# Layer 1 feed-forward with the tokens stationary: gate and up products turned round, then transposed

## The chip, the cores and the metric

The kernel runs on the 8 cores of one Trainium2 chip, each core with one batch element of the same program and no exchange between cores. The time of a run is the device time, in microseconds (us), of the slowest core. The profile is one execution, taken by the hardware profiler, and its rows below are of the slowest core, core 0. The engines are PE (TensorE: matmuls; its weight loads have a row of their own, PEld), DVE (VectorE), ACT (ScalarE), POOL (GpSimd) and SP (which issues the DMAs here).

## The reference, cut to what matters

Four layers run one after the other on 100 tokens of 256 features: a media cross-attention with a feed-forward (layer 0), a layer of two "experts" with self-attention, cross-attention and a gated feed-forward (layer 1), and two memory layers (2 and 3). The change is in the last step of layer 1:

```python
mi = rms_norm(hidden_states, ln_post_attn_w)          # [100, 256]
v_out = jax.nn.silu(mi @ v_gate) * (mi @ v_up) @ v_down   # 256 -> 688 -> 256
l_out = jax.nn.silu(mi @ l_gate) * (mi @ l_up) @ l_down
hidden_states = hidden_states + jnp.where(vm, v_out, l_out)   # vm: which expert a token has
```

A token has one expert, so the kernel multiplies its features by the mask of each expert (`vm` and `lm`, one of them 1 and the other 0) and adds the products of both.

## The kernel before

Everything is written out by hand: for each engine there is one instruction stream in order, and semaphores (`wait_ge`, `then_inc`) order the streams. Activations lie feature-major: features on the 128 partitions (2 chunks of 128, `C = 2`), the 100 tokens along the free axis. All of it is float32; PE does one such matmul in two passes, and each pass has a weight load and a matmul record in the trace.

Around the change the order is this.

1. PE multiplies the context by `wcd` (L806); DVE adds it to `x` in `residual` (L1209).
2. DVE makes the operands `xe` (`operands`, four instructions at L1188): `x` times the norm's weight times `vm` or `lm`. They are not yet divided by the norm. Meanwhile ACT squares `x` (L940), and PE sums the squares over the features in `var(4)` (L407), which spreads the mean to all 128 partitions. ACT takes the root (L943), DVE the reciprocal (L1193), and two products give it masked per expert (L1463, L1464).
3. `keep_warm` (L455) are matmuls whose result nobody reads, two of them on either side of `var(4)`.
4. `gu_batch(i)` makes gate and up: the 688 hidden features are 6 tiles of 128 (the last has 48 rows), in batches of 3, 2 and 1 tiles (`GU`). For each tile and each of gate and up, `dense` (L431) accumulates 4 matmuls (2 experts by 2 chunks), the weight tile stationary and the 100 tokens moving. That is 48 matmuls, 96 records.
5. For each batch DVE scales the gate by the norm (L1475), ACT takes silu in place (L1121), DVE scales up by the two masked norms (L1478, twice) and multiplies by silu (L1482, twice). The result `hexp` has one copy for each expert.
6. `down_batch` (L830) multiplies `hexp` by `wdown`, 24 matmuls (48 records), into two banks; `residual` adds them to `x` (L1209). Layer 2 starts from that `x` (L431 with `wmem`).

The weights `wgu` and `wdown` are loaded by SP long before. ACT loads an activation table (L924) each time it goes to another kind of function; `table(...)` places these loads. Layers 2 and 3 have the other pattern of interest: their scores have the tokens stationary (L868), their probabilities are transposed by PE (L884), and `token_sums` (L414) gives a mean of squares per token as a column, one number on each of 100 partitions, whose root and reciprocal (L946, L1197) are 100x1.

Of the kernel before, what the change touches and what calls it, by code (L numbers as in the profile page):

```python
# [77 lines left out]

GU = [[0, 1, 2], [3, 4], [5]]
VEC = {n: k for k, n in enumerate(  # L80
# [3 lines left out]
VAR_BANK = [1, 1, 1, 1, 7, 4, 4]  # L84
TOKEN_COL = {2: 0, 5: 1, 6: 2}
PARTS = [(0, 2, 0), (2, 4, 0), (4, 8, 1), (8, 12, 2)]


def build_layers(nc, ins, out):
    ctx = ExitStack()  # L90
    with ctx:
        def sb(name, shape, dt=FP32):
            return ctx.enter_context(nc.sbuf_tensor(name, shape, dt))
# [11 lines left out]
        wo_mean = sb("wo_mean", [P, M0])  # L105
        rtok = sb("rtok", [P, 3])
        lm = sb("lm", [P, S])
# [99 lines left out]

        gsilu = flat[:, 0:600].rearrange("p (m t) -> p m t", m=FC1)
        hexp = flat[:, 1200:2400].rearrange("p (e m t) -> p e m t", e=2, m=FC1)
# [43 lines left out]
        sa_made, fold_mm, fold_ok = sem("sa_made"), sem("fold_mm"), sem("fold_ok")  # L253
        gu_silu, gu_h, gu_v = sem("gu_silu"), sem("gu_h"), sem("gu_v")

# [140 lines left out]
        def _(pe):  # L396
# [411 lines left out]
            keep_warm(2, 5)  # L808
            var(4)
            keep_warm(2, 5)  # L810
            pe.wait_ge(xe_l, 3)
            pe.wait_ge(load["gu"], 64)

            def gu_batch(i):
                for g in range(2):
                    for m in GU[i]:
                        rows = min(P, FF1 - m * P)
                        k = (m - GU[i][0]) * S
                        last = dense(ps[0:rows, 2 * i + g, k:k + S],
                                     [(wgu[:, g, e, c, m * P:m * P + rows], xe[:, e, c, :])  # L820
                                      for e in range(2) for c in range(C)])
                    last.then_inc(mm["gu"], 1)

            def down_batch(i):
                pe.wait_ge(gu_v, i + 1)
                for c in GU[i]:
                    rows = min(P, FF1 - c * P)
                    for m in range(C):
                        for e in range(2):
                            last = pe.matmul(ps[:, 6 + m, 0:S], wdown[0:rows, e, c, m * P:(m + 1) * P],  # L830
                                             hexp[0:rows, e, c, :], start=c == 0 and e == 0,
                                             stop=c == FC1 - 1 and e == 1)
                return last

            for i in range(len(GU)):
                gu_batch(i)
            pe.wait_ge(load["down"], 64)
            for i in range(len(GU)):
                last = down_batch(i)
            last.then_inc(mm["dn"], 1)  # L840
# [78 lines left out]
        def _(act):  # L919
# [7 lines left out]
            def norm(n, then, centre=False, token=None):  # L927
                if centre:
                    act.wait_ge(centred, n + 1)
                    src = xc  # L930
                else:
                    if n == 2:
                        act.wait_ge(ev["f2"], 1)
                    elif n == 3:
                        act.wait_ge(ev["d1"], 1)
                    elif n == 4:
                        act.wait_ge(ev["cd"], 1)
                    src = x
                if n < 5:
                    act.activation(xn[:, :, :], src[:, :, :], ACT.Square).then_inc(squared, 1)  # L940
                act.wait_ge(var_mm, n + 1)
                if n < 5:
                    act.activation(rstd[:, :], ps[:, VAR_BANK[n], 0:S], ACT.Sqrt, bias=(eps5 if centre else eps6)[:, 0:1])\  # L943
                       .then_inc(std_ok, 1)
                if token is not None:
                    act.activation(rtok[0:S, token:token + 1], ps[0:S, VAR_BANK[n], P:P + 1], ACT.Sqrt,  # L946
                                   bias=eps6[0:S, 0:1]).then_inc(tok_std, 1)
                if then is not None:
                    table(then)
# [166 lines left out]
            table(ACT.Sqrt)  # L1116
            norm(4, ACT.Silu)
            for i, ms in enumerate(GU):
                rows = min(P, FF1 - ms[0] * P)
                act.wait_ge(gu_h, i + 1)  # L1120
                act.activation(gsilu[0:rows, ms[0]:ms[-1] + 1, :], gsilu[0:rows, ms[0]:ms[-1] + 1, :], ACT.Silu)\  # L1121
                   .then_inc(gu_silu, 1)
            table(ACT.Exp)


            for l in (2, 3):
                a_ = AM[l]
                if l == 3:
                    table(ACT.Sqrt)
                act.wait_ge(mm[f"qm{l}"], 1)  # L1130
                act.activation(qm, ps[:, 3, 0:S], ACT.Copy, scale=D ** -0.5).then_inc(ev[f"qm{l}"], 1)
                if l == 3:
                    norm(5, ACT.Exp, token=1)
                act.wait_ge(a_["nmax"], 1)
                for n, (c0, c1, j) in enumerate(PARTS):
                    k0, k1, at = chunk_start(c0), min(SK, chunk_start(c1 - 1) + P), PIECES[j][0]
                    act.activation(probs[:, k0:k1], ps[0:S, j, k0 - at:k1 - at], ACT.Exp, bias=negmax[0:S, 0:1],
                                   scale=1.0 if l == 2 else rtok[0:S, 1:2],
                                   accum_out=den3[0:S, n:n + 1]).then_inc(a_["p_exp"], 1)
                table(ACT.Sigmoid)  # L1140
                act.wait_ge(a_["rb_mm"], 1)
                act.activation(rbc[:, 0:S], ps[:, 0, 0:S], ACT.Copy).then_inc(a_["rb_sb"], 1)
                for m in range(C):
                    act.wait_ge(mm[f"g{l}"], m + 1)
                    act.activation(gate[:, m, :], ps[:, 5 + 2 * m, 0:S], ACT.Sigmoid, bias=vcol(f"b{l}", m))\
                       .then_inc(ev[f"g{l}"], 1)
            table(ACT.Sqrt)
            norm(6, None, token=2)

        @block.vector  # L1150
        def _(dve):
# [47 lines left out]
            def token_norm(n, g):  # L1199
                k = TOKEN_COL[n]  # L1200
                dve.wait_ge(spread_mm, k)
                for c in range(C):
                    dve.scalar_tensor_tensor(x[:, c, :], fused[:, c, :], vcol(g, c), ps[:, VAR_BANK[n], 0:S], ALU.mult,
                                             ALU.mult).then_inc(norm_ok, 1)
# [252 lines left out]


            residual("cd", 0)
            operands("cd", "ln_post")  # L1460
            deviations(4)
            rv, rl = xc[:, 0, :], xc[:, 1, :]
            dve.tensor_tensor(rv, rstd[:, :], vm[:, :], ALU.mult)  # L1463
            chain(dve.tensor_tensor(rl, rstd[:, :], lm[:, :], ALU.mult))  # L1464
            for i, ms in enumerate(GU):
                rows, m0, m1 = min(P, FF1 - ms[0] * P), ms[0], ms[-1] + 1
                def tokens(ap):
                    return ap[0:rows].unsqueeze(1).to_broadcast([rows, len(ms), S])

                def bank(g):  # L1470
                    return ps[0:rows, 2 * i + g, 0:len(ms) * S].rearrange("p (m t) -> p m t", t=S)


                dve.wait_ge(mm["gu"], 2 * i + 1)
                dve.tensor_tensor(gsilu[0:rows, m0:m1, :], bank(0), tokens(rstd[:, :]), ALU.mult).then_inc(gu_h, 1)  # L1475
                dve.wait_ge(mm["gu"], 2 * i + 2)
                for e, re in enumerate((rv, rl)):
                    last = dve.tensor_tensor(hexp[0:rows, e, m0:m1, :], bank(1), tokens(re), ALU.mult)  # L1478
                chain(last)
                dve.wait_ge(gu_silu, i + 1)  # L1480
                for e in range(2):
                    last = dve.tensor_tensor(hexp[0:rows, e, m0:m1, :], hexp[0:rows, e, m0:m1, :],  # L1482
                                             gsilu[0:rows, m0:m1, :], ALU.mult)
                last.then_inc(gu_v, 1)
# [3 lines left out]
            for l in (2, 3):  # L1488
                a_ = AM[l]
                if l == 3:  # L1490
                    token_deviations(1)
                for j, (k0, k1) in enumerate(PIECES):
# [7 lines left out]
                else:  # L1500
                    chain(dve.tensor_reduce(negmax[0:S, 1:2], negmin3[0:S, 0, :], AX.X, ALU.max, negate=True))
                    dve.wait_ge(tok_ok, 2)
                    dve.tensor_tensor(negmax[0:S, 0:1], negmax[0:S, 1:2], rtok[0:S, 1:2], ALU.mult).then_inc(a_["nmax"], 1)
                for n in range(3):
# [23 lines left out]
                last.then_inc(squared, 1)  # L1528
            token_deviations(2)
            token_norm(6, "n3")  # L1530
# [171 lines left out]
```

## Time and profile before

| | |
|---|---|
| median of 3 runs | 231.75 us |
| the profiled execution, its own time | 232.13 us |
| its span, slowest core, first to last instruction | 230.1 us (the cores: 227.7 to 230.1) |
| busy share of the span | PE 93%, PEld 77%, DVE 58%, ACT 53%, POOL 15% |
| stage of gate and up (chain of the end) | 184.30 to 194.71 us |
| stage of the down products | 194.71 to 200.43 us |

The profiled execution is some 2 us longer than its span, for what lies before the first and after the last instruction. A row of the trace gives a start, a duration and the engine's idle time before it, with what ended that. Matmuls are pipelined: a matmul's duration is its latency, and what a stream of them costs is the distance between starts.

### The profile page before, as it was taken

To read this page: it belongs to the slowest core of one execution; us is meant where nothing else is said; L and a number is where in the kernel's file an instruction comes from. 1 tells how busy PE (TensorE), PEld (TensorE's weight loads), DVE (VectorE), ACT (ScalarE), POOL (GpSimd) and SP (SyncE) were. 2 spreads that over 40 slices of the span, in tenths; PEclk is the share of its full clock that TensorE was granted. 3 is DMA by queue.
4 is the path that set the end of the run, shared out by engine and by line. 5 is a ranking of instruction groups with operands and counts; after the bars stand their busy time and mean duration, and the time that the engine had idled before them with its cause. 6 is when DMAs were issued, how large, how long until landed. Compare 5 with 4: busy or idle time off the path is not lost.

```text
span 230.1 us, 4362 instructions; the slowest of 8 cores (227.7 to 230.1 us)
## 1 busy us (share of the span) xinstructions
PE 215.1 (93%) x1698; PEld 176.7 (77%) x1698; DVE 132.9 (58%) x336; ACT 121.4 (53%) x265; POOL 34.4 (15%) x50
## 2 busy tenths in 40 slices
PE   7978989999999999999999999999999799989992
PEld 7966678879978968898995787557777599849581
DVE  0449976668679666404237829999940437044543
ACT  3453675637759954714463822066688532136663
POOL 3014920020000510091004005600000000000000
PEclk9999999999999999999999999999999999999999
DMA  5972699940000000113444434990000000000000
GB/s 141 278 163 51 240 362 333 316 168 1 0 3 0 0 3 0 29 39 58 72 71 68 66 59 136 312 287 3 3 3 3 1 0 4 0 0 3 0 0 18
DMA packets 9238, 18.95 MB, mean 82 GB/s; under 512 B 1946, under 2 KB 6402, under 8 KB 8706
## 3 DMA queue, kind: packets, MB, share of 16 engines
q1 hardware_dynamic: 9218, 18.68, 29.4%
q8 instruction: 13, 0.21, 0.4%
q14 instruction: 7, 0.06, 0.1%
HBM read 16.35 MB, written 0.10 MB: 72 GB/s over the span
## 4 chain that ended last, share of the span: by engine, by line
PE 66%; DVE 17%; DMA 5%; ACT 5%; issue 3%; POOL 2%; SPq 1%; DVEq 0%; POOLq 0%; ACTq 0%
PE ps L523 10%; PE ps L431 8%; PE ps L500 7%; PE ps L509 7%; DMA rawT<-in_ctxT 5%; PE ps L764 4%; PE ps L750 4%; DVE wide L1262 3%; PE ps L892 3%; PE ps L830 2%; PE ps L717 2%; PE ps L455 2%; PE ps L606 2%; PE ps L583 2%; PE ps L614 2%
## 5 line engine op out<-in xcount | busy, mean ns | idle before, releaser
L523 PE MATMUL ps<-pt,split 128*128 128x384 f32 (+5 forms) x144 | 35.9, 362 | 0.8 <-DVE pt L1283 0.8
L1006 ACT ACTIVATE pt<-ps 128x384 fp32r<-128x384 f32 (+5 forms) x48 | 23.6, 501 | 22.2 <-PE ps L509 22.1
L500 PE MATMUL ps<-split,qr 128*128 128x512 f32 (+3 forms) x117 | 32.2, 400 | 2.9 <-DVE qr L1242 1.5
L1283 DVE TENSOR_TENSOR pt<-ps,pt 128x384 fp32r<-128x384 f32 (+5 forms) x48 | 27.1, 569 | 11.7 <-ACT pt L1006 11.4
L1103 ACT ACTIVATE wide<-ps 128x400 f32<-128x400 f32 (+1 forms) x48 | 21.1, 505 | 15.8 <-PE ps L750 15.6
L1262 DVE CUSTOM_DVE_ANT_0 wide<-ps,bias 128x512 f32<-128x512 f32 (+3 forms) x39 | 24.6, 653 | 6.2 <-PE ps L500 6.2
L523 PEld LDWEIGHTS ps<-pt,split 128*128 128x128 f32 (+1 forms) x144 | 23.9, 189 | 4.6 <-DVE pt L1283 2.4
L509 PE MATMUL ps<-ident,wide 128*128 128x128 f32 (+1 forms) x156 | 25.0, 273 | 0.7 <-ACT wide L999 0.7
L1399 DVE TENSOR_REDUCE negmin<-ps 128x1 f32<-128x512 f32 (+5 forms) x42 | 24.9, 647 | 0.9 <-PE ps L717 0.8
L500 PEld LDWEIGHTS ps<-split,qr 128*128 128x128 f32 (+1 forms) x117 | 19.6, 185 | 6.9 <-DVE qr L1242 1.8
L509 PEld LDWEIGHTS ps<-ident,wide 128*128 128x128 f32 (+1 forms) x156 | 19.3, 137 | 5.3 <-issue 1.4
L999 ACT ACTIVATE wide<-wide,negmax 128x1444 f32<-128x1444 f32 (+1 forms) x13 | 19.5, 1497 | 5.9 <-DVE negmax L1267 5.7
L924 ACT ACT_TABLE_LOAD x16 | 20.5, 1283 | 1.0 <-PEq L1695 0.7
L455 PE MATMUL ps<-qr 128*128 128x512 f32 x50 | 16.7, 418 | 0.0
L717 PE MATMUL ps<-split,qr 128*128 128x512 f32 (+3 forms) x39 | 16.1, 413 | 0.1
L750 PE MATMUL ps<-qr,split 128*128 128x400 f32 (+1 forms) x48 | 15.7, 377 | 0.1
L717 PEld LDWEIGHTS ps<-split,qr 128*128 128x128 f32 (+1 forms) x39 | 7.0, 180 | 5.2 <-DVE negmin L1399 4.4
L764 PE MATMUL ps<-wide 128*32 128x100 f32 (+1 forms) x384 | 10.7, 252 | 0.0
L431 PEld LDWEIGHTS ps<-xe,early 128*128 128x128 f32 (+1 forms) x96 | 10.5, 180 | 0.2
L431 PE MATMUL ps<-xe,early 128*128 128x100 f32 (+1 forms) x96 | 10.6, 271 | 0.0
L764 PEld LDWEIGHTS ps<-wide 128*32 128x32 f32 (+1 forms) x384 | 8.1, 109 | 3.0 <-issue 1.5
L750 PEld LDWEIGHTS ps<-qr,split 128*128 128x128 f32 (+1 forms) x48 | 8.3, 182 | 2.3 <-issue 0.9
(222 smaller groups left out, 331.8 us busy)
## 6 DMA issues: line engine op xcount, KB each, us to landing
early<-in_gu SPq DMA_DIRECT2D x4, 688.0 KB, 9.7
early<-in_w SPq DMA_DIRECT2D x2, 1024.0 KB, 12.8
wqkv<-in_qkv SPq DMA_DIRECT2D x2, 768.0 KB, 15.8
split<-bias SPq DMA_DIRECT2D x32, 45.1 KB
early<-in_down SPq DMA_DIRECT2D x2, 640.0 KB, 11.8
early<-in_wq SPq DMA_DIRECT2D x1, 1024.0 KB, 6.1
early<-in_wo SPq DMA_DIRECT2D x1, 1024.0 KB, 9.5
wgate<-in_wgate SPq DMA_DIRECT2D x2, 512.0 KB, 10.1
```

What stands on the lines that cost most here:

```text
L431: last = pe.matmul(dst, w, v, start=n == 0, stop=n == len(ops) - 1)
L455: pe.matmul(ps[:, bank, :], qlo[:, 0:P], qlo[:, 0:512], start=True, stop=True)
L500: last = pe.matmul(dst, w[:, col:col + m], v[:, k0:k1], start=i == 0, stop=i == 2)
L509: last = pe.transpose(ps[0:chunk_rows(c), 3 + tt % RING, u * P:(u + 1) * P], wide[:, slot0(k, u), chunk_start(c):chunk_start(c) + chunk_ro ...
L523: last = pe.matmul(ps[:, 6, 0:w], lh[0:kr, c, :], rh[0:kr, tt % RING, 0:w], start=c == 0 and i == 0, stop=c == CHUNKS - 1 and i == 2)
L717: last = pe.matmul(ps[0:c1 - c0, j, 0:k1 - k0], qf[:, r, c0:c1], kst[:, r, k0:k1], start=True, stop=True)
L750: pe.matmul(ps[0:kr, bank1(t), 0:QUADS * S], kst[:, r, ks:ks + kr], qz[:, r, :, :].rearrange("p g q -> p (g q)"), start=True, stop=True).t ...
L764: last = pe.matmul(ps[HQ * g:HQ * (g + 1), 6, 0:S], cvx[0:kr, c, g, w:w + HQ], pt32[0:kr, t % RING1, g * S:(g + 1) * S], start=c == 0, sto ...
L1006: act.activation(pthi[0:kr, tt % RING, 0:w], ps[0:kr, 3 + tt % RING, 0:w], ACT.Copy).then_inc(a["pt_hi"], 1)
L1262: dve.tensor_tensor_reduce(out=wide[0:m, s, k0:k1], in0=ps[0:m, j, 0:k1 - k0], in1=bias[0:m, k0:k1], scale=-1.0, scalar=FMAX, op0=ALU.add, ...
L1283: dve.tensor_tensor(ptlo[0:kr, tt % RING, 0:w], ps[0:kr, 3 + tt % RING, 0:w], pthi[0:kr, tt % RING, 0:w].bitcast(FP32), ALU.subtract).then ...
L1399: dve.tensor_reduce(negmin3[0:rows, slot1(n), j:j + 1], ps[0:rows, j, 0:k1 - k0], AX.X, ALU.max)\
```

## The change

Gate and up are made token-major: the operands `xe` (100 tokens wide) are stationary and the weights move, 384 columns at a time for the first half of the hidden features and 304 for the second (`GU` now lists two column ranges). A half and one of gate or up is a sum of 4 matmuls into one bank, [100 tokens x 384 or 304]. The norm is now a number per token, that is per partition: `token_var(4)` in place of `var(4)`, and a column of `rtok` (which gets a fourth; later users move up by one). ACT takes silu straight from the bank, with `rtok` as its scale. DVE makes the product of up, `rtok` and silu in one instruction (`hprod`). PE transposes `hprod` in 6 tiles of 128, three into each of two banks, and DVE multiplies the transposed tiles by `vm` and `lm` to get `hexp`. The columns of `hprod` beyond 688 are set to zero once. The down products are the same 24 matmuls in the same order. The transposes of the first half stand between the gate and the up product of the second, those of the second half after the first down tile.

```diff
-GU = [[0, 1, 2], [3, 4], [5]]
+GU_TILES = 3
+GU = [(0, GU_TILES * P), (GU_TILES * P, FF1)]
...
-TOKEN_COL = {2: 0, 5: 1, 6: 2}
+TOKEN_COL = {2: 0, 4: 1, 5: 2, 6: 3}
...
-        gsilu = flat[:, 0:600].rearrange("p (m t) -> p m t", m=FC1)
+        gsilu, hprod = flat[0:S, 0:FF1], flat[0:S, 2400:2400 + FC1 * P]
...
             keep_warm(2, 5)
-            var(4)
+            token_var(4)
             keep_warm(2, 5)
             pe.wait_ge(xe_l, 3)
             pe.wait_ge(load["gu"], 64)
 
-            def gu_batch(i):
-                for g in range(2):
-                    for m in GU[i]:
-                        rows = min(P, FF1 - m * P)
-                        k = (m - GU[i][0]) * S
-                        last = dense(ps[0:rows, 2 * i + g, k:k + S],
-                                     [(wgu[:, g, e, c, m * P:m * P + rows], xe[:, e, c, :])
-                                      for e in range(2) for c in range(C)])
-                    last.then_inc(mm["gu"], 1)
...
+            def gu_product(h, g):
+                n0, n1 = GU[h]
+                for n, (e, c) in enumerate([(e, c) for e in range(2) for c in range(C)]):
+                    last = pe.matmul(ps[0:S, 2 * h + g, 0:n1 - n0], xe[:, e, c, :], wgu[:, g, e, c, n0:n1],
+                                     start=n == 0, stop=n == 2 * C - 1)
+                last.then_inc(mm["gu"], 1)
+
+            def gu_transposes(h):
+                pe.wait_ge(gu_h, h + 1)
+                for i in range(GU_TILES):
+                    c = GU_TILES * h + i
+                    last = pe.transpose(ps[:, 4 + h, i * S:(i + 1) * S], hprod[:, c * P:(c + 1) * P], ident[0:S, 0:S])
+                last.then_inc(gu_t, 1)
+
+            def down_tile(c):
+                rows = min(P, FF1 - c * P)
+                if c % GU_TILES == 0:
+                    pe.wait_ge(gu_v, c // GU_TILES + 1)
+                for m in range(C):
+                    for e in range(2):
...
-            for i in range(len(GU)):
-                gu_batch(i)
+            gu_product(0, 0)
+            gu_product(0, 1)
+            gu_product(1, 0)
+            gu_transposes(0)
+            gu_product(1, 1)
             pe.wait_ge(load["down"], 64)
-            for i in range(len(GU)):
-                last = down_batch(i)
+            for c in range(FC1):
+                last = down_tile(c)
+                if c == 0:
+                    gu_transposes(1)
...
-            norm(4, ACT.Silu)
-            for i, ms in enumerate(GU):
-                rows = min(P, FF1 - ms[0] * P)
-                act.wait_ge(gu_h, i + 1)
-                act.activation(gsilu[0:rows, ms[0]:ms[-1] + 1, :], gsilu[0:rows, ms[0]:ms[-1] + 1, :], ACT.Silu)\
-                   .then_inc(gu_silu, 1)
+            norm(4, ACT.Silu, token=1)
+            act.wait_ge(tok_ok, 2)
+            for h, (n0, n1) in enumerate(GU):
+                act.wait_ge(mm["gu"], 2 * h + 1)
+                act.activation(gsilu[:, n0:n1], ps[0:S, 2 * h, 0:n1 - n0], ACT.Silu, scale=rtok[0:S, 1:2]).then_inc(gu_silu, 1)
...
+            dve.memset(hprod[:, FF1:FC1 * P], 0.0)
             residual("cd", 0)
             operands("cd", "ln_post")
-            deviations(4)
-            rv, rl = xc[:, 0, :], xc[:, 1, :]
-            dve.tensor_tensor(rv, rstd[:, :], vm[:, :], ALU.mult)
-            chain(dve.tensor_tensor(rl, rstd[:, :], lm[:, :], ALU.mult))
...
+            token_deviations(1)
+            dve.wait_ge(tok_ok, 2)
+            for h, (n0, n1) in enumerate(GU):
+                dve.wait_ge(gu_silu, h + 1)
+                dve.wait_ge(mm["gu"], 2 * h + 2)
+                dve.scalar_tensor_tensor(hprod[:, n0:n1], ps[0:S, 2 * h + 1, 0:n1 - n0], rtok[0:S, 1:2], gsilu[:, n0:n1],
+                                         ALU.mult, ALU.mult).then_inc(gu_h, 1)
+                dve.wait_ge(gu_t, h + 1)
+                tiles = ps[:, 4 + h, 0:GU_TILES * S].rearrange("p (m t) -> p m t", t=S)
+                for e, m in enumerate((vm, lm)):
+                    last = dve.tensor_tensor(hexp[:, e, GU_TILES * h:GU_TILES * (h + 1), :], tiles,
+                                             m[:, :].unsqueeze(1).to_broadcast([P, GU_TILES, S]), ALU.mult)
                 last.then_inc(gu_v, 1)
             residual("dn", 6)
```

## Rows read from the trace of the kernel before

**Rows 1.** Page, granted TensorE clock in 40 slices of the span, tenths of full speed.
```profile
PEclk9999999999999999999999999999999999999999
```
**Rows 2.** Chain that ended last, from 180 us: start us, us, what.
```profile
181.57 0.70 PE ps L806 x4
...
182.30 0.38 DVE x L1209
...
182.70 0.38 ACT xn L940
...
183.12 0.69 PE ps L407 x4
183.81 0.49 PE ps L455 x2
184.30 10.41 PE ps L431 x96
194.71 5.71 PE ps L830 x48
...
200.45 0.38 DVE x L1209
```
**Rows 3.** Windows of core 0: PE, PEld, DVE, ACT, POOL busy; clock, DMA.
```profile
184.10:194.60 10.50, 10.50 (x97) 10.27 (x95) 5.07 (x14) 2.40 (x5) 0.00 (x0) 1.00 0.01 2
194.60:200.50 5.90, 5.81 (x50) 5.50 (x48) 1.03 (x6) 1.77 (x3) 0.00 (x0) 1.00 0.00 0
```
**Rows 4.** Groups by form, 184 to 206 us: shapes xcount, busy us, mean ns.
```profile
L431 PEld LDWEIGHTS ps<-xe,early 128*128 128x128 f32 x80 | 9.1, 192 | 0.1
L431 PE MATMUL ps<-xe,early 128*128 128x100 f32 x80 | 9.1, 275 | 0.0
```
**Rows 5.** Timeline, tokens stationary: the value product of layer 1's self-attention.
```profile
118.19 1.55 PEld L431 LDWEIGHTS ps<-wqkv,xe 128*100 128x100 f32 x8
118.27 1.89 PE L431 MATMUL ps<-wqkv,xe 128*100 128x256 f32 x8
```
**Rows 6.** Timeline, tokens stationary: layer 2's scores, 512 columns moving.
```profile
201.97 2.67 PE L868 MATMUL ps<-rawT,wide 128*100 128x512 f32 x6
202.48 0.17 PEld L868 LDWEIGHTS ps<-rawT,wide 128*100 128x100 f32 x1 [0.26 <-issue]
202.91 0.17 PEld L868 LDWEIGHTS ps<-rawT,wide 128*100 128x100 f32 x1 [0.26 <-issue]
...
203.34 0.17 PEld L868 LDWEIGHTS ps<-rawT,wide 128*100 128x100 f32 x1 [0.26 <-issue]
203.76 0.17 PEld L868 LDWEIGHTS ps<-rawT,wide 128*100 128x100 f32 x1 [0.26 <-issue]
```
**Rows 7.** Timeline of PE, layer 2: transposes (L884) between value products (L892).
```profile
207.48 0.51 PE L884 MATMUL ps<-ident,wide 100*128 100x100 f32 x4
207.83 0.61 PE L892 MATMUL ps<-ptm,rawn 128*128 128x100 f32 x4
208.28 0.51 PE L884 MATMUL ps<-ident,wide 100*128 100x100 f32 x4
208.66 1.14 PE L892 MATMUL ps<-ptm,rawn 128*128 128x100 f32 x8
```
**Rows 8.** Line L884, duration of its matmuls, ns min/median/max.
```profile
L884 PE MATMUL ps<-ident,wide x24: 247/249/307, 206.1 to 221.1; 100*128 100x100 f32 x20, 100*82 100x100 f32 x4
```
**Rows 9.** Timeline of PE, layer 1's first norm: spread sums (L407), token sums (L414).
```profile
113.82 0.69 PE L407 MATMUL ps<-xn,avg 128*128 128x100 f32 x4
114.34 0.43 PE L414 MATMUL ps<-avg,xn 128*100 128x1 f32 x4
114.64 0.33 PE L431 MATMUL ps<-xe,wqkv 128*128 128x100 f32 x1
```
**Rows 10.** Timeline, the start of the changed stage.
```profile
182.30 0.37 DVE L1209 TENSOR_TENSOR x<-ps,x 128x200 f32<-128x200 f32 x1 [0.78 <-PE ps L806]
...
183.17 0.55 DVE L1188 SCALAR_TENSOR_TENSOR xe<-x,vec,lm 128x100 f32<-128x100 f32 x2
...
183.59 0.71 PE L455 MATMUL ps<-qr 128*128 128x512 f32 x2
183.85 0.34 ACT L943 ACTIVATE rstd<-ps,eps 128x100 f32<-128x100 f32 x1 [0.78 <-PE ps L407]
...
184.14 10.57 PE L431 MATMUL ps<-xe,early 128*128 128x100 f32 x96
184.21 1.28 ACT L924 ACT_TABLE_LOAD   x1
```
**Rows 11.** Groups by form, whole span: small DVE and ACT instructions, mean ns.
```profile
L1137 ACT ACTIVATE wide<-ps,negmax,rtok 100x256 f32<-100x256 f32 x2 | 1.1, 558 | 2.1 <-DVE negmax L1503 2.1
...
L1203 DVE SCALAR_TENSOR_TENSOR x<-wide,vec,ps 128x100 f32<-128x100 f32 x4 | 1.1, 312 | 0.4 <-PE ps L425 0.4
...
L1478 DVE TENSOR_TENSOR wide<-ps,xc 128x300 f32<-128x300 f32 x2 | 0.8, 464 | 2.1 <-PE ps L431 2.1
```
**Rows 12.** Timeline, a product with a scalar per partition (200 elements).
```profile
112.94 0.43 DVE L1211 SCALAR_TENSOR_TENSOR x<-ps,tgate,x 128x200 f32<-128x200 f32 x1 [6.80 <-PE ps L614]
```

More of the change, by code:

```diff
@@ L105, in build_layers @@
         wo_mean = sb("wo_mean", [P, M0])
-        rtok = sb("rtok", [P, 3])
+        rtok = sb("rtok", [P, 4])
         lm = sb("lm", [P, S])
@@ L253, in build_layers @@
         sa_made, fold_mm, fold_ok = sem("sa_made"), sem("fold_mm"), sem("fold_ok")
-        gu_silu, gu_h, gu_v = sem("gu_silu"), sem("gu_h"), sem("gu_v")
+        gu_silu, gu_h, gu_t, gu_v = sem("gu_silu"), sem("gu_h"), sem("gu_t"), sem("gu_v")
         AM = {l: {n: sem(f"a{l}_{n}") for n in ["s_mm", "nmax", "p_exp", "rden", "t_mm", "pt_v",
@@ L824, in down_batch @@
[L824 to L832, printed above, removed]
-                return last
@@ new lines, in down_tile @@
+            def down_tile(c):
[4 more added lines that the diff above has]
+                    for e in range(2):
+                        last = pe.matmul(ps[:, 6 + m, 0:S], wdown[0:rows, e, c, m * P:(m + 1) * P],
+                                         hexp[0:rows, e, c, :], start=c == 0 and e == 0,
+                                         stop=c == FC1 - 1 and e == 1)
+                return last
@@ L941, in norm @@
                 act.wait_ge(var_mm, n + 1)
-                if n < 5:
+                if n < 4:
                     act.activation(rstd[:, :], ps[:, VAR_BANK[n], 0:S], ACT.Sqrt, bias=(eps5 if centre else eps6)[:, 0:1])\
@@ L1132, in _ @@
                 if l == 3:
-                    norm(5, ACT.Exp, token=1)
+                    norm(5, ACT.Exp, token=2)
                 act.wait_ge(a_["nmax"], 1)
@@ L1137, in _ @@
                     act.activation(probs[:, k0:k1], ps[0:S, j, k0 - at:k1 - at], ACT.Exp, bias=negmax[0:S, 0:1],
-                                   scale=1.0 if l == 2 else rtok[0:S, 1:2],
+                                   scale=1.0 if l == 2 else rtok[0:S, 2:3],
                                    accum_out=den3[0:S, n:n + 1]).then_inc(a_["p_exp"], 1)
@@ L1147, in _ @@
             table(ACT.Sqrt)
-            norm(6, None, token=2)
+            norm(6, None, token=3)
         @block.vector
@@ L1200, in token_norm @@
                 k = TOKEN_COL[n]
-                dve.wait_ge(spread_mm, k)
+                dve.wait_ge(spread_mm, k - 1)
                 for c in range(C):
@@ L1456, in _ @@
             dve.tensor_tensor(cT, cT, rden1, ALU.mult).then_inc(b["o_ev"], 1)
+            dve.memset(hprod[:, FF1:FC1 * P], 0.0)
             residual("cd", 0)
             operands("cd", "ln_post")
-            deviations(4)
-            rv, rl = xc[:, 0, :], xc[:, 1, :]
-            dve.tensor_tensor(rv, rstd[:, :], vm[:, :], ALU.mult)
-            chain(dve.tensor_tensor(rl, rstd[:, :], lm[:, :], ALU.mult))
[L1465 to L1483, printed above, removed]
+            token_deviations(1)
[10 more added lines that the diff above has]
+                                             m[:, :].unsqueeze(1).to_broadcast([P, GU_TILES, S]), ALU.mult)
                 last.then_inc(gu_v, 1)
@@ L1490, in _ @@
                 if l == 3:
-                    token_deviations(1)
+                    token_deviations(2)
                 for j, (k0, k1) in enumerate(PIECES):
@@ L1501, in _ @@
                     chain(dve.tensor_reduce(negmax[0:S, 1:2], negmin3[0:S, 0, :], AX.X, ALU.max, negate=True))
-                    dve.wait_ge(tok_ok, 2)
-                    dve.tensor_tensor(negmax[0:S, 0:1], negmax[0:S, 1:2], rtok[0:S, 1:2], ALU.mult).then_inc(a_["nmax"], 1)
+                    dve.wait_ge(tok_ok, 3)
+                    dve.tensor_tensor(negmax[0:S, 0:1], negmax[0:S, 1:2], rtok[0:S, 2:3], ALU.mult).then_inc(a_["nmax"], 1)
                 for n in range(3):
@@ L1528, in _ @@
                 last.then_inc(squared, 1)
-            token_deviations(2)
+            token_deviations(3)
             token_norm(6, "n3")
```

## The prediction

> **What bounds the kernel now.** I read the chain of the end first. Over the changed stretch it runs on PE alone: the gate and up products fill 184.30 to 194.71 us, the down products follow at once, and only after them comes DVE's residual, which releases layer 2 [rows 2]. The reader should see that no DVE or ACT line stands between the two PE lines: scaling, silu and the products by the masks are hidden. The windows say the same: PE is busy 10.50 of 10.50 us in the first stage, DVE 5.07, ACT 2.40, and the DMA share is 0.01, so the weights are there [rows 3]. So only PE's time, or a new wait of PE, can move the end; the DVE work saved is worth nothing by itself. The granted clock is 1.00 in both windows, the upper level (2.4 GHz), and 9 tenths or more in all 40 slices [rows 1, 3].
>
> Inside the stage the bound is the weight load. 96 records in 10.41 us are 108 ns each [rows 2], while the matmul's own latency is 275 ns and a load is listed with 192 ns, and PEld is busy 10.27 of 10.50 us [rows 3, 4]. What 100 moving columns would cost by themselves follows from the two places where the tokens are stationary already. 8 records of 256 columns start from 118.27 us and the last ends 1.89 us later; less one latency of 0.38 us (the median of that form) that is 1.51 us for 7 distances, 216 ns each, or 0.84 ns a column [rows 5]. At 512 columns the weight loads, which follow the matmuls, stand 0.43 us apart: 0.84 ns a column again [rows 6]. So 100 columns would need 84 ns and the load stretches them to 108.
>
> **The change part by part.**
>
> *Gate and up.* 48 matmuls (96 records) become 16 (32 records): 16 records of 384 columns at 0.84 ns, 322 ns each, are 5.15 us; 16 of 304 columns, 255 ns each, are 4.09 us. Together 9.24 us against 10.41: **-1.17 us**. The loads of the stationary tokens (0.17 us each in rows 6, 100 columns) lie beside the matmul before: in rows 6 the load unit sits idle 0.26 us between two of them. With the bounds of the column price (0.834 to 0.845 by the two rows) the term is -1.1 to -1.25.
>
> *Six transposes.* Four transposes of this very shape (100 tokens by 128) take 0.35 and 0.38 us from the first start to the next product's start [rows 7], 88 to 95 ns each; six are 0.53 to 0.57. I take **+0.55 us**. The upper end is their full latency, 249 ns each [rows 8]: 1.49 us. Against the lower price speaks a rule: the Trainium skill, "TensorE: Matmul & The Clock Gate", Part 4, gives about 275 ns for a 128x128 transpose inside a kernel. By it six cost 1.65 us and the whole change would come out 0.35 us slower than before. The trace agrees with that figure as a latency (249 ns) and not as a price in a stream (88 to 95).
>
> *The norm.* Four records that spread the mean go, four token sums come. In layer 1's first norm the former take 0.52 us from start to the next group's start and the latter 0.30 [rows 9]; in this stage the former take 0.47 (183.12 to 183.59) [rows 2, 10]. So **-0.15 us**, bounds -0.2 and 0. It counts only as long as PE doesn't then wait for the operands: `xe` is ready at 183.72 [rows 10]. Token sums would end their issue at about 183.45, the two keep-warm matmuls of 512 columns carry PE to about 183.95, so the first product starts 0.2 us after the operands are there.
>
> *Edits costed at nothing, with their cover.* The memset on DVE (100x80) stands ahead of the residual, where DVE idles 0.78 us for the `wcd` product [rows 10]; without that cover it would cost about 0.2 us. The root, the reciprocal and the new wait of ACT for `rtok` come before the first silu: the table load of 1.28 us starts at 184.21 and the column's reciprocal runs on DVE meanwhile, while the first gate product ends near 186.7. Behind that wait on ACT stand only the two silus and the table load for layer 2, which has until 201.7. The DVE work falls from 18 instructions over 128 partitions to 7; off the path.
>
> *The hand-offs of PE to DVE and back.* Each is new, and I follow them with starts at 184.0. PE issues: gate of half one to 186.6, up to 189.2, gate of half two to 191.2, transposes to 191.5, up to 193.55, down tile 0 (8 records of 119 ns [rows 2], 0.95 us) to 194.5, transposes to 194.8, down tiles 1 and 2 to 196.7, tiles 3 to 5 to 199.5. DVE's product with a scalar per partition costs 312 ns at 100 and 430 at 200 elements [rows 11, 12], so some 0.63 us at 384 and 0.54 at 304. A silu from PSUM with such a scale takes 558 ns at 256 [rows 11], some 0.7 at 384. Then: the first product is ready at 189.35 + 0.63 = 190.0, wanted at 191.2; `hexp` of half one (two instructions of 464 ns at 300 elements [rows 11]) at 191.7 + 0.95 = 192.65, wanted at 193.55; `hexp` of half two at 194.95 + 0.95 = 195.9, wanted at 196.7. The narrow one is the second product: up of half two drains at about 193.75, DVE ends at 194.3, and PE wants it at 194.5. Behind that wait on PE stand the transposes and all further down products. Cover 0.2 us; price 0, bounds 0 and +0.2 (a DVE product one third dearer).
>
> *The sum.* -1.17 + 0.55 - 0.15 = **-0.77 us**, against the profiled execution's span of 230.1 us (232.13 us with what lies around it, 0.4 above the median of the runs). After the stage nothing is late instead: layer 2 starts from the residual, its loads are done, and no other engine or queue carries work from before (POOL 0.00, DMA 0.00 in the windows [rows 3]), so the tail moves as a whole. I forecast 231.75 - 0.75 = **231.0 us**, -0.3%. A measurement of this kernel can tell about 2% (4.6 us) from no change, so the verdict should be no change.
>
> **The rivals.**
>
> (a) *The transposes cost their latency.* That is what the figure of the rule above would do as a mechanism: PE would neither overlap a transpose with its neighbours nor with the next product. From 1.32 - 0.77 = 0.55 us for six it decides; at 249 ns each the six cost 1.49 us, 0.94 more than I take: +0.17, 231.9 us, the other side of no change. Against it: rows 7, where four of them pass in 0.35 us. For it: those rows have loads of other operands around them, and here the three stand between two wide products.
>
> (b) *The wide products don't hide their weight loads.* 32 loads of 0.17 us [rows 6] laid bare are +5.3 us, half of each bare +2.7: 231.75 - 0.77 + 2.7 = 233.7 us, slower. It decides from 24 ns per record (0.77 / 32). For it: in rows 6 a load doesn't start as soon as the one before has ended, but 0.26 us later, near the end of the matmul before. Against it: the distances of rows 5 and 6 contain the loads already.
>
> (c) *The change doesn't shorten PE's stage because a hand-off takes back what it gives.* Place: the second `gu_h` wait. If DVE's product came 0.95 us later than I reckon (the whole cover of down tile 0 again), PE would stand for 0.75 us and the time be 231.75. For it: ACT and DVE are now in one chain with PE, where before PE never waited. Against: DVE would have to take 1.5 us for 304 elements.
>
> (d) *The down products gain too.* Their records stand 119 ns apart (5.71 us for 48), those of gate and up 108 [rows 2], though tokens and loads have the same widths. Were the difference due to the batches' waits, which the new order spreads otherwise, 48 by 11 ns is 0.5 us more: 230.5 us. Against it: no DVE line stands in the chain there.
>
> **How the numbers follow.** Forecast 0.75 (230.6 to 231.4 us); (a) 0.07; (b) 0.04; (c) 0.07; (d) 0.07. The range that leaves out no more than 2 in 10 starts from the lower bounds of the terms (-1.25 + 0.5 - 0.2 = -0.95: 230.8) and takes in (a) and (c), and 0.6 us at either side for the distance between the profiled run and the median of before: 230.0 to 232.5. Faster by over 2% (under 227.1 us) has no mechanism in the rows: 0.02. Slower by over 2% (over 236.4) would take (b) in full: 0.03. Within 2%: 0.95.
>
> **What the profile after would show.** The chain of the end should name wide matmuls for about 9.2 us and the transposes for some 0.55 in two pieces, with the down products at 5.7 again, and no DVE or ACT line between; the residual of the down products should start 0.7 to 0.8 us earlier after the `wcd` product than now (18.88 us from 181.57 to 200.45 [rows 2]). PE idle ahead of a transpose, with DVE as the releaser, shows (c); starts of wide records more than 0.35 us apart show (b); a transpose triple of more than 0.4 us shows (a). The forecast is wrong if the stage shrinks as reckoned and the total does not, which would mean that something outside it moved.

## The result, and the profile after

The changed kernel took 230.53 us (median of 19 runs) against 231.79 us of the kernel before (19 runs). Without the few runs that a lower granted clock on some cores made longer, the ratio is 0.9948, 95% interval 0.9931 to 0.9966: faster by 0.3 to 0.7%, no change by the 2% bound. Forecast were 231.0 us and -0.3%: the measured time lies in the range of 230.0 to 232.5, but 0.07 us under the 230.6 to 231.4 that had 0.75 of the chances.

In the profiled execution core 1 is the slowest, with a span of 229.5 us. Its chain of the end answers to [rows 2] (start us, us, what):

```profile
181.86 0.70 PE ps L807 x4
...
182.58 0.38 DVE x L1218
...
183.41 0.51 PE ps L415 x4
183.92 0.57 PE ps L456 x2
184.49 7.21 PE ps L818 x24
191.70 0.26 PE ps L826 x3
191.96 2.05 PE ps L818 x8
194.00 0.87 PE ps L835 x8
194.87 0.31 PE ps L826 x3
195.18 4.65 PE ps L835 x40
...
199.85 0.38 DVE x L1218
```

The chain is still PE's alone from the token sums (L415) to the residual; the new hand-offs put no DVE or ACT line into it. From the start of the `wcd` product (L807) to the start of the residual (the second L1218) it is 199.85 - 181.86 = 17.99 us, against 18.88 before. All experiments below are measured by this distance, called the stretch, on core 0 unless another is named. It hardly varies: from residual to residual the eight cores of before lie between 18.14 and 18.15 us, those of after between 17.26 and 17.27. The change is worth 0.89 us in the trace, a little more than the 0.7 to 0.8 that the prediction named for this distance.

The windows answer to [rows 3]: products and first transposes, then the down products (columns: PE, PEld, DVE, ACT, POOL busy; clock, DMA share, GB/s).

```profile
184.33:193.84 9.51, 9.51 (x36) 5.59 (x35) 1.54 (x4) 3.97 (x6) 0.00 (x0) 1.00 0.00 0
193.84:199.85 6.01, 5.97 (x52) 5.71 (x50) 1.38 (x3) 0.00 (x0) 0.00 (x0) 1.00 0.02 4
```

PE is busy all through, at the upper clock (1.00). The weight load, 10.27 of 10.50 us before, is now busy 5.59 of 9.51: it has gone from setting the pace to lying beside. The timeline of the hand-offs, core 1:

```profile
183.46 0.55 DVE L1197 SCALAR_TENSOR_TENSOR xe<-x,vec,lm 128x100 f32<-128x100 f32 x2
...
183.78 0.71 PE L456 MATMUL ps<-qr 128*128 128x512 f32 x2
...
187.17 0.58 ACT L1131 ACTIVATE wide<-ps,rtok 100x384 f32<-100x384 f32 x1 [1.44 <-PE ps L818]
...
189.79 0.62 DVE L1476 SCALAR_TENSOR_TENSOR wide<-ps,rtok,wide 100x384 f32<-100x384 f32 x1 [5.37 <-PE ps L818]
191.28 0.49 PEld L826 LDWEIGHTS ps<-ident,wide 100*128 100x128 f32 x3
191.53 0.42 PE L826 MATMUL ps<-ident,wide 100*128 100x100 f32 x3
...
191.79 2.21 PE L818 MATMUL ps<-early,xe 128*100 128x304 f32 x8
...
192.38 0.46 DVE L1481 TENSOR_TENSOR wide<-ps,lm 128x300 f32<-128x300 f32 x1
...
193.84 1.03 PE L835 MATMUL ps<-wide,early 128*128 128x100 f32 x8
194.11 0.54 DVE L1476 SCALAR_TENSOR_TENSOR wide<-ps,rtok,wide 100x304 f32<-100x304 f32 x1 [1.27 <-PE ps L818]
194.70 0.29 PEld L826 LDWEIGHTS ps<-ident,wide 100*128 100x128 f32 x3
194.71 0.47 PE L826 MATMUL ps<-ident,wide 100*128 100x100 f32 x3
...
195.02 4.80 PE L835 MATMUL ps<-wide,early 128*128 128x100 f32 x40
```

No PE row here has an idle time in brackets. The tight place is the second DVE product: it ends at 194.65, and the weight load of the first transpose that needs it starts at 194.70, with its record at 194.71. In the first set the load went 0.25 us ahead (191.28 for 191.53). So the second hand-off is late by a little, though PE shows no idle time: the three records stand 86 ns apart in the first set, (0.42 - 0.248) / 2, and 110 in the second, (0.47 - 0.249) / 2.

### The profile page after: what moved, and what is told of

Its sections match the earlier page's. It is cut to its first block, busy times and chain, and to the rows that moved or that the text cites. A ratio compares the mean times of both kernels' runs of the same rounds, so it can differ in the third digit from the quotient of the medians.

```text
span 229.5 us, 4234 instructions; the slowest of 8 cores (227.0 to 229.5 us)
## 1 busy us (share of the span) xinstructions
PE 215.1 (94%) x1640; PEld 173.3 (76%) x1640; DVE 129.0 (56%) x326; ACT 121.3 (53%) x264; POOL 34.4 (15%) x50
## 2 busy tenths in 40 slices
DMA packets 9238, 18.95 MB, mean 83 GB/s; under 512 B 1946, under 2 KB 6402, under 8 KB 8706
## 4 chain that ended last, share of the span: by engine, by line
PE 68%; DVE 13%; DMA 6%; ACT 5%; POOL 3%; issue 2%; SPq 1%; DVEq 0%; POOLq 0%; ACTq 0%
PE ps L524 10%; PE ps L501 9%; PE ps L510 7%; DMA ident<-in_ident 6%; PE ps L765 4%; PE ps L751 4%; PE ps L818 4%; PE ps L432 4%; PE ps L902 3%; PE ps L835 2%; PE ps L718 2%; PE ps L456 2%; PE ps L607 2%; PE ps L584 2%; DVE wide L1271 2%
## 5 line engine op out<-in xcount | busy, mean ns | idle before, releaser
L501 PE MATMUL ps<-split,qr 128*128 128x512 f32 (+3 forms) x117 | 33.3, 415 | 2.2 <-DVE negmin L1271 2.1
L501 PEld LDWEIGHTS ps<-split,qr 128*128 128x128 f32 (+1 forms) x117 | 21.0, 195 | 5.8 <-issue 2.7
L718 PE MATMUL ps<-split,qr 128*128 128x512 f32 (+3 forms) x39 | 16.1, 412 | 0.1
L718 PEld LDWEIGHTS ps<-split,qr 128*128 128x128 f32 (+1 forms) x39 | 7.0, 180 | 5.1 <-DVE negmin L1408 4.4
L818 PE MATMUL ps<-early,xe 128*100 128x384 f32 (+1 forms) x32 | 9.6, 452 | 0.0
L456 PEld LDWEIGHTS ps<-qr 128*128 128x128 f32 x50 | 8.6, 190 | 1.2 <-issue 0.3
```

The lines of the kernel that those rows point to most:

```text
L456: pe.matmul(ps[:, bank, :], qlo[:, 0:P], qlo[:, 0:512], start=True, stop=True)
L501: last = pe.matmul(dst, w[:, col:col + m], v[:, k0:k1], start=i == 0, stop=i == 2)
L718: last = pe.matmul(ps[0:c1 - c0, j, 0:k1 - k0], qf[:, r, c0:c1], kst[:, r, k0:k1], start=True, stop=True)
```

## The experiments

The theory was that the change gains because the load of 128 stationary columns set the pace of gate and up, and that everything else it moves is hidden or small. Each run tests one term.

**wide_moving**: is it the weight load that sets the pace before? In the kernel before, each gate and up matmul moves 128 columns in place of 100.

```diff
-        xe = sb("xe", [P, 2, C, S])
+        xe_all = sb("xe", [P, 2 * C * S + P - S])
+        xe = xe_all[:, 0:2 * C * S].rearrange("p (e c s) -> p e c s", e=2, c=C)
...
-                        k = (m - GU[i][0]) * S
-                        last = dense(ps[0:rows, 2 * i + g, k:k + S],
-                                     [(wgu[:, g, e, c, m * P:m * P + rows], xe[:, e, c, :])
+                        k = (m - GU[i][0]) * P
+                        last = dense(ps[0:rows, 2 * i + g, k:k + P],
+                                     [(wgu[:, g, e, c, m * P:m * P + rows], xe_all[:, (e * C + c) * S:(e * C + c) * S + P])
```

> The kernel before, but each gate and up matmul moves 128 columns in place of 100 (the next chunk's first 28 columns, or zeros, go along, and their results are not read). Measure: distance from the start of the wcd product to the start of the residual of the down products, 18.88 us before. Theory (the weight load of 128 columns sets the pace, 112 ns a record): 18.88 to 19.1 us, records still 110 to 114 ns apart. Rival (moving columns set the pace, and the change gained by something else): 96 records x 28 columns x 0.84 ns = +2.3 us, 21.1 us.

Measured: 179.65 to 198.91, 19.26 us, +0.38 by this measure, the products +0.40 (10.81 for 10.41 in the chain):

```profile
179.65 0.70 PE ps L807 x4
...
182.37 10.81 PE ps L432 x96
193.18 5.71 PE ps L831 x48
...
198.91 0.38 DVE x L1210
```

The +2.3 us of the rival are out, but it is 0.16 over the theory's end. The timelines of PE say where that comes from. First 11 records of the kernel before with full tiles, and 14 of its last tile, which has only 48 stationary columns:

```profile
189.81 1.39 PE L431 MATMUL ps<-xe,early 128*128 128x100 f32 x11
...
193.35 1.36 PE L431 MATMUL ps<-xe,early 128*48 128x100 f32 x14
```

A group's length is (n - 1) distances and one duration: (1.39 - 0.275) / 10 = 111.5 ns for full tiles, and (1.36 - 0.249) / 13 = 85.5 ns for the narrow one. The same two groups with 128 columns moving:

```profile
189.79 1.28 PE L432 MATMUL ps<-xe,early 128*128 128x128 f32 x10
...
191.48 1.69 PE L432 MATMUL ps<-xe,early 128*48 128x128 f32 x14
```

Full tiles: (1.28 - 0.275) / 9 = 111.7 ns, unchanged though 28% more columns move. The narrow tile: (1.69 - 0.272) / 13 = 109.1 ns, in proportion to the columns (85.5 x 1.28 = 109.4). 16 narrow records by 24 ns are 0.38 us, the whole difference. So the kernel before held both cases already: with 128 stationary columns the load sets the pace, with 48 the moving columns do. A price that is the same for every record would not explain it either: records with 48 stationary columns pass at 85.5 ns. The Trainium skill, "TensorE: Matmul & The Clock Gate", section "LDWEIGHTS (loading the stationary operand)", states a load as about the number of columns over 1.2 (ns), whatever the rows; worked out from it, an estimate of 107 ns for 128 columns and 40 for 48. The trace agrees within 5 ns where the load binds (111.7).

**transposes_twice**: what does a transpose cost in the stream? In the changed kernel each set is issued twice.

```diff
-                for i in range(GU_TILES):
+                for i in list(range(GU_TILES)) * 2:
                     c = GU_TILES * h + i
                     last = pe.transpose(...)
```

> The changed kernel with each set of three transposes issued twice into the same places, six transposes more. Measure as before: 17.99 us in the changed kernel. Theory (a transpose costs its distance in the stream, 86 to 95 ns): +0.5 to +0.6 us, 18.5 us. Rival (a) (it costs its latency of 249 ns): +1.5 us, 19.5 us. If the hand-off to the first down tile has less cover than reckoned, some 0.1 us more than the theory says.

Measured: 180.71 to 199.22, 18.51 us, +0.52: 87 ns for each of the six. The chain shows the two sets at 0.52 and 0.56 us for six each, 0.26 and 0.31 for three in the changed kernel:

```profile
180.71 0.70 PE ps L807 x4
...
190.55 0.52 PE ps L826 x6
...
193.98 0.56 PE ps L826 x6
...
199.22 0.38 DVE x L1218
```

The surplus of the second set, 0.04 to 0.05 us, is the same for six as for three: it belongs to the late hand-off and not to the transposes, as halves_512 below bears out. Rival (a) falls. The figure of about 275 ns, which the prediction weighed from the Trainium skill, "TensorE: Matmul & The Clock Gate", Part 4, compares here with a latency (a median of 249 ns listed for one) and not with a price.

**no_cover**: how much of the second hand-off does down tile 0 hide?

```diff
-            for c in range(FC1):
-                last = down_tile(c)
-                if c == 0:
-                    gu_transposes(1)
+            gu_transposes(1)
+            for c in range(FC1):
+                last = down_tile(c)
```

> The changed kernel with the second three transposes ahead of down tile 0 in place of behind it, so that PE has nothing to do while DVE makes the second product. Measure as before: 17.99 us in the changed kernel. Theory (down tile 0, 0.87 us, covers the wait for a DVE product of 0.54 us and the drain before it, almost to the end): +0.75 to +0.9 us, 18.8 us, with PE idle ahead of the transposes and DVE as releaser. If the hand-off had wide cover or none was needed: 0 to +0.2 us.

Measured: 179.73 to 198.68, 18.95 us, +0.96, a little over what was expected. PE stands idle 0.79 us ahead of the transposes, with DVE's product as releaser. Idle time counts from the modelled end of the last wide record; from start to start, the first transpose is 1.20 us behind that record (191.46 to 192.66) in place of 0.25 (191.28 to 191.53 in the changed kernel), which is 0.95 of the 0.96.

```profile
191.46 0.42 PE L818 MATMUL ps<-early,xe 128*100 128x304 f32 x1
...
191.98 0.53 DVE L1475 SCALAR_TENSOR_TENSOR wide<-ps,rtok,wide 100x304 f32<-100x304 f32 x1 [1.27 <-PE ps L818]
...
192.66 0.45 PE L826 MATMUL ps<-ident,wide 100*128 100x100 f32 x3 [0.79 <-DVE wide L1475]
```

So one down tile in front of these transposes is worth 0.96 us, more than the change gains: without it there the change would have gained nothing (18.95 against 18.88).

**spread_too**: is PE's queue or the operands what releases the first product? The spread sums are made again, ahead of the token sums: `var` makes both where its number is in `TOKEN_COL`, as 4 now is.

```diff
-            token_var(4)
+            var(4)
```

> The changed kernel with the four records that spread the mean of squares to all partitions made again, ahead of the token sums (nobody reads them). Measure as before: 17.99 us in the changed kernel. Theory (PE's queue and not the operands releases the first product): 4 records x 112 ns = +0.4 to +0.5 us, 18.4 us. Rival (the products wait for the operands on DVE anyway): 0 to +0.1 us.

Measured: 179.80 to 198.24, 18.44 us, +0.45 as expected for four records by 112 ns.

```profile
179.80 0.70 PE ps L807 x4
...
198.24 0.38 DVE x L1218
```

PE's queue releases the product, and what is put into it there is paid in full. That what is taken from it is gained in full doesn't follow: the operands are ready at 184.01 (183.46 + 0.55), 0.32 us before the first product starts.

**early_after** and **early_before**: the two keep-warm matmuls ahead of the products should then be pure cost, as long as the clock holds without them. In both kernels PE waits for each operand by itself, these two matmuls go, and the sums move behind the first gate product (here the changed kernel; the other has `var(4)` in the same place).

```diff
-            token_var(4)
-            keep_warm(2, 5)
-            pe.wait_ge(xe_l, 3)
...
                 for n, (e, c) in enumerate([(e, c) for e in range(2) for c in range(C)]):
+                    if h == 0 and g == 0:
+                        pe.wait_ge(xe_l, 3 + n)
...
             gu_product(0, 0)
+            token_var(4)
...
                         last = dve.scalar_tensor_tensor(xe[:, e, c, :], x[:, c, :], vcol(g, c), m[:, :], ALU.mult, ALU.mult)
+                        if name == "cd" and (e, c) != (1, C - 1):
+                            last.then_inc(xe_l, 1)
```

> The changed kernel with an earlier start: PE waits for each of the four operand instructions by itself instead of for all, the two keep-warm matmuls ahead of the products go, and the token sums move behind the first gate product. Measure: from the start of the wcd product to the residual of the down products, 17.99 us in the changed kernel. Theory (PE's queue alone sets this stretch): the first wide product starts 1.0 us earlier, the token sums cost some 0.4 to 0.5 us again behind it, so 17.3 to 17.5 us; the time 0.55 to 0.7 us below the changed kernel's, some 0.8% below the one before. Rival (the norm per token then comes too late for the first silu, and the hand-off to the transposes is exposed): 17.9 us or more, with PE idle ahead of the first transposes.

> The same earlier start in the kernel before: each operand waited for by itself, no keep-warm matmuls ahead of the products, the norm's spread sums behind the first gate batch. Measure: 18.88 us in the kernel before. Theory (the same, the start has nothing to do with which operand is stationary): 0.4 to 0.7 us less, 18.2 to 18.5 us; a little less than in the changed kernel, since four records of 112 ns don't cover a DVE instruction of 0.28 us. Rival (only the turned products leave PE room for it, as the norm at 128x100 with its reciprocal of 0.78 us comes too late): 18.8 us or more.

Measured, changed kernel: 180.68 to 198.21, 17.53 us, -0.46, a little over the 17.3 to 17.5 that were expected. The first product starts 1.60 us after the `wcd` product in place of 2.47, and the token sums and the switches around them take some 0.4 us of that back:

```profile
180.68 0.69 PE L807 MATMUL ps<-xc,wcd 128*128 128x100 f32 x4 [0.45 <-DVE xc L1467]
...
182.28 2.80 PE L817 MATMUL ps<-early,xe 128*100 128x384 f32 x8 [0.42 <-DVE xe L1197]
...
184.91 0.43 PE L415 MATMUL ps<-avg,xn 128*100 128x1 f32 x4
```

No PE idle appears ahead of the transposes, and the granted clock is 1.00 from 182.2 to 198.2. The time is 230.11 us; its ratio to the kernel before is 0.9923 (0.9893 to 0.9953). Measured, kernel before: 181.51 to 199.94, 18.43 us, -0.45, also at a clock of 1.00; 231.09 us, ratio 0.9974 (0.9953 to 0.9994).

```profile
181.51 0.70 PE ps L806 x4
...
199.94 0.38 DVE x L1212
```

The earlier start is worth the same in both, so it has nothing to do with the operands' roles; the small difference that was expected between the two is not there. It adds to the change: the changed kernel with it has the shortest stretch and the lowest median of all that were run, though the intervals of the ratios with and without it overlap.

**halves_512**: parts of 512 and 176 columns, four and two transposes.

```diff
-GU_TILES = 3
+GU_TILES = 4
```

> The changed kernel with unequal parts: 512 and 176 columns, four and two transposes, in place of 384 and 304. Measure as above: 17.99 us in the changed kernel. Theory (wide records cost 0.84 ns a column and nothing else): the two products cost 9.25 us again. But the first part's two DVE instructions of 400 elements (0.57 us each) come out about 0.1 us after PE wants them for down tile 0, so 18.0 to 18.2 us. If a record has a fixed cost beside its columns, the products' time would not change either, there being 32 records again; if the weight load shows at 176 columns, it would be up to 16 x 0.02 us = 0.3 us longer.

Measured: 180.25 to 198.48, 18.23 us, +0.24. In the chain the products take 8.06 and 1.20, 9.26 us together, what 384 and 304 cost (7.21 + 2.05). With 32 records either way the sum can't tell a fixed cost of a record; the distances can: 149 ns for 176 columns, 256 for 304, 322 for 384, 429 for 512, so 0.84 to 0.85 ns a column, and no load shows even at 176. The loss lies at the first down tile. DVE's last instruction before it ends at 192.38 (191.82 + 0.56). The last wide record starts at 192.18, so the next could start at 192.33, and the down product starts at 192.53: PE waited for DVE, 0.2 us (the chain names no DVE line here, since PE's modelled end of 192.49 is later than DVE's), and the first down tile takes 1.11 us in the chain in place of 0.87.

```profile
191.82 0.56 DVE L1482 TENSOR_TENSOR wide<-ps,lm 128x400 f32<-128x400 f32 x1
```

```profile
182.89 8.06 PE ps L818 x24
...
191.29 1.20 PE ps L818 x8
...
192.53 1.11 PE ps L835 x8
```

The direction was foreseen, the size was 0.03 over the range. This run also settles what makes the second transposes dearer in the changed kernel. Here they stand between the same down records, but DVE's product of 176 columns is done early, at 193.00, and the two transposes stand 0.09 us apart, (0.34 - 0.25), as in the first set: with the hand-off in time the surplus is gone.

```profile
192.60 0.40 DVE L1476 SCALAR_TENSOR_TENSOR wide<-ps,rtok,wide 100x176 f32<-100x176 f32 x1 [0.21 <-PE ps L818]
```

```profile
193.47 0.34 PE L826 MATMUL ps<-ident,wide 100*128 100x100 f32 x2
```

**after_again**: the changed kernel unaltered.

> The changed kernel once more, unaltered, for a time beside those of the earlier start on the same chip. Measure: 17.99 us again within 0.02 us; the time 0.3 to 0.7% below the kernel before. If the 1.2 us that the medians of the first timing showed were more than the stage's 0.89 us, it should be over 0.5% again; if the rest was scatter of the loads at the start, it may come out at 0.4%.

Measured: 181.18 to 199.18, 18.00 us; 230.82 us against 231.66, ratio 0.9949 (0.9927 to 0.9971).

## Why the prediction was right, by its steps

*Gate and up, -1.17 us.* It was the weight load, and the term holds: starts of the wide records stand 322 ns (384 columns) and 256 ns (304) apart, 7.20 + 2.05 = 9.25 us against the 9.24 reckoned. The value before was mis-sized by a little: the chain's 10.41 us leave out the start of the pipeline, and from start to start the 96 records take 194.64 - 184.14 = 10.50. So -1.25 us. Not all of it is the load's pace. 80 full records by 111.6 ns and 16 narrow ones by 85.5 are 10.30 us; the other 0.20 lie at the two ends of the narrow tile, where neighbours stand further apart than either kind does (timeline of PE, narrow windows):

```profile
192.93 0.28 PE L431 MATMUL ps<-xe,early 128*128 128x100 f32 x1
193.14 0.29 PE L431 MATMUL ps<-xe,early 128*48 128x100 f32 x1
...
194.46 0.25 PE L431 MATMUL ps<-xe,early 128*48 128x100 f32 x1
194.64 0.35 PE L830 MATMUL ps<-wide,early 128*128 128x100 f32 x1
194.83 0.39 PE L830 MATMUL ps<-wide,early 128*128 128x100 f32 x2
```

The turned products have no narrow tile, so these 0.20 us went too. Against that, more columns move than before: 32 records with 11008 columns in place of 96 with 9600.

*Transposes, +0.55.* Measured 0.57 in the chain, and 0.52 for six more; the other 0.05 are the late hand-off's. Rival (a) would decide from 0.55 + 0.77 = 1.32 us for the six, not from 0.55 as its sentence can be read.

*The norm, -0.15.* From the first sum to the first keep-warm matmul 0.37 us (183.41 to 183.78) in place of 0.47: -0.10. That PE starts after the operands was right: they are ready at 184.01, the first product starts at 184.33.

*Edits costed at nothing.* The memset takes 0.12 us and DVE still idles 0.69 us behind it; the first silu waits for PE (1.44 us), not for `rtok`.

*The hand-offs, 0 to +0.2.* 0.05, at the second product. The cover of 0.2 us was not there: down tile 0 takes 0.87 us and not 0.95, DVE starts 0.27 us after it (193.84 to 194.11) and not 0.2, and PE wants the product for the weight load, which goes ahead of the transposes. no_cover shows what the whole of it would have cost.

*Not in the sum:* the down products take 5.70 us from start to start (199.85 - 193.84 less 0.31 of transposes) where they took 5.81 (200.45 - 194.64). That is -0.11. In the kernel before they begin right behind the narrow tile, and the second record starts 0.19 us after the first (194.64 to 194.83); in the changed kernel it starts 0.09 after it, and from there on the full records stand 112 ns apart in both. That leaving the narrow tile is what stretches this distance was not tried. It is not rival (d), whose number, 230.5 us, the first timing happens to meet: its 108 and 119 ns are means, the one with 16 narrow records in it, the other with the stretched places, and no gain spread over 48 records shows.

Together -1.25 + 0.52 + 0.05 - 0.10 - 0.11 = -0.89 us, the measured stretch; -0.77 was forecast. The mechanism was right; that the sum came so close is in part luck, since the misses (-0.08, -0.03, +0.05, +0.05, -0.11) have both signs. Rival (a) fell by transposes_twice. (c) is there with 0.05 us and not with the 0.75 that it needed. (b) fell by the distance of 322 ns, and by halves_512, where even 176 columns hide their loads.

The median moved by 1.26 us in the first timing, more than the stretch, and by 0.84 in the second, about as much. The rest of the kernel explains nothing of it: from the residual to the end of the span it is 29.69 us before and 29.72 after on the mean of the cores. The start does scatter: the first residual starts between 179.87 and 182.30 us on the cores of before, and its mean over the cores lies between 180.63 and 181.18 in the ten runs, whose kernels are alike up to there but for a memset. A change of 0.89 us (ratio 0.9962) lies within both intervals. Whether the other 0.4 us of the first timing is that scatter alone stays open.

## What to carry to other kernels

Ask of every stream of matmuls which of the two sets the distance of its records, the stationary columns or the moving ones; one narrower tile in the same stream can show it without an experiment, as here. Where the load does, turning the operands round gains the difference of the two streams (10.50 to 9.25 us here), and the transposes that this asks for are priced by their distance in the stream (87 ns), not by their latency (249). The gain then hangs on what PE does while DVE makes the transposes' input: one tile of other work in the right place was worth more than the whole change. And a hand-off can be late without idle time of the engine; look at when the weight load starts.

## What the runs showed of the hardware

Two things were not expected. A stream of float32 records with 128 stationary columns runs at 111.7 ns whether 100 or 128 columns move. And around the tile with 48 stationary columns neighbours stand further apart: 0.21 us into it (192.93 to 193.14), 0.18 and 0.19 out of it (194.46, 194.64, 194.83), in place of 0.09 to 0.11. Why was not tried; a change of shape alone is not enough, for in halves_512 transposes (100 rows by 128 columns) between down records (128 by 128) stand at the usual 0.09 us.
